# Four changes of order and place in the opening of a paged-attention kernel on eight cores

### Which function is being tuned?

```python
x = x + einsum('bsi,boi->bso', x, L0_weight[id0])      # 512x512 chosen per row
x = x + einsum('bij,bkj->bik', x, L1_weight[id1])      # 512x512 chosen per row
# attention: 32 query heads, 8 key heads, D = 128, 512 cached keys in 16 pages of 32, 128 new keys
q, k, v = x @ Wq.T, x @ Wk.T, x @ Wv.T
q = rope(rmsnorm(q, q_norm_w), pos); k = rope(rmsnorm(k, k_norm_w), pos)
k_all = concat([k_cache[block_table], k]); v_all = concat([v_cache[block_table], v])
probs = softmax(where(valid, q @ k_all.T * SCALE, -1e30))
x = x + (probs @ v_all) @ Wo.T
x = x + (x @ W.T + b) + ((x @ A[id3]) @ Bm[id3]) * 2.0
```

### What does the change do?

- GpSimd no longer waits for layer 0 before it issues the first pair's cache gathers; they follow the weight gathers at once.
- In step -1 TensorE turns group 0's cached keys right after the new keys' projection, ahead of both halves of the queries. VectorE's order there becomes: low part of the cached keys, rotation of the first half of the queries, rotation of the new keys.
- In the rotation of queries, the product with the cosine goes to PSUM (ps_o) for groups 0 and 1 too; before, these two groups wrote it to qrot in SBUF, and the sum then had both operands in SBUF.
- Group 2's cached keys are turned (TensorE) and evicted (ScalarE) in step 1 and no longer at the end of step 0.

```diff
@@ gpsimd
-            pool.wait_ge(l0_done, KC)
             gather_caches(LC)
@@ scalar, n == 0
                     exp(3)
-                    keys_high(2)
                     new_value_high()
@@ scalar, n == 1
                         queries_high(1, 1)
+                        keys_high(2)
                         wq_high(3, 0)
@@ vector, query_rotation
-                    q_cos = rot if g < EARLY else by_head(ps_o[:, :])
+                    q_cos = by_head(ps_o[:, q_heads(g, part)])
                     nc.vector.tensor_tensor(q_cos, q, table(0, 0, D, at), ALU.mult)
...
                     nc.vector.tensor_tensor(rot, q_cos, turned, ALU.add).then_inc(q_rot, 1)
@@ vector, n == -1
+                    keys_low()
+                    query_rotation(0)
                     key_rotation()
-                    query_rotation(0)
-                    keys_low()
                     queries_low(0)
@@ tensor, queries()
                         last.then_inc(q_done, 1)
-                        if n == -1 and part == 0:
-                            cached_keys(0)
@@ tensor, n == -1
                     new_keys()
+                    cached_keys(0)
                     queries()
@@ tensor, n == 0
                     new_key_turn()
-                    cached_keys(2)
@@ tensor, n > 0
                     if n == 1:
                         queries_turn(1, 1)
-                    elif has(1):
+                    if has(1):
                         cached_keys(n + 1)
```

### Where does the old version spend its time?

How to read it: one execution, slowest core, us unless ns; L and a number is a source line. 1 busy time by engine, 2 the same in 40 slices (tenths; PEclk the granted TensorE clock), 3 DMA queues, 4 the chain that set the end, 5 groups by cost and what they waited for, 6 DMA issues and landing times.

```text
span 182.8 us, 3012 instructions; the slowest of 8 cores (177.8 to 182.8 us)
## 1 busy us (share of the span) xinstructions
PE 168.3 (92%) x990; PEld 147.3 (81%) x990; DVE 140.9 (77%) x317; ACT 125.4 (69%) x292; POOL 98.9 (54%) x102
## 2 busy tenths in 40 slices
PE   5969748995988999999999999999999999999993
PEld 5969636893966789888888888898889887878983
DVE  2261443679998999799969987997999499788942
ACT  2040204584879969986998798879868877889420
POOL 6604506445724992589068808461754446948860
PEclk9999996997899999999999999999999999999999
DMA  2996946999773296638574935363437312400001
GB/s 32 295 288 175 298 160 194 265 318 361 237 238 114 51 307 221 196 122 229 147 229 149 233 107 205 115 187 126 145 118 221 125 43 66 111 0 0 4 0 57
DMA packets 9023, 29.67 MB, mean 162 GB/s; under 512 B 1392, under 2 KB 1776, under 8 KB 9008
## 3 DMA queue, kind: packets, MB, share of 16 engines
q1 hardware_dynamic: 7056, 22.99, 41.2%
q0 software_dynamic: 1952, 6.49, 12.4%
HBM read 29.21 MB, written 0.26 MB: 161 GB/s over the span
## 4 chain that ended last, share of the span: by engine, by line
PE 64%; DVE 12%; DMA 9%; ACT 6%; issue 4%; POOL 3%; DVEq 0%; ACTq 0%
PE ps_t L1094 7%; PE ps_a L203 7%; PE ps_a L205 7%; PE ps_a L204 7%; PE ps_a L1086 6%; DMA probs<-in_w,rows_at 5%; PE ps_s L203 4%; PE ps_s L205 4%; PE ps_s L204 4%; DMA cache<-in_kv,rows_at 4%; PE ps_o L203 3%; PE ps_o L205 3%; PE ps_o L204 3%; PE ps_t L1024 2%; PE ps_a L1045 2%
## 5 line engine op out<-in xcount | busy, mean ns | idle before, releaser
L516 ACT ACTIVATE probs<-probs,shift 128x640 f32<-128x640 f32 x32 | 26.8, 837 | 8.1 <-DVE shift L759 8.1
L759 DVE CUSTOM_DVE_ANT_0 probs<-ps_s,mask,rq 128x640 f32<-128x640 f32 x32 | 26.8, 877 | 1.7 <-PE ps_s L205 1.7
L670 DVE TENSOR_TENSOR ptl<-ps_t,pth 128x512 fp32r<-128x512 f32 x37 | 24.6, 686 | 3.3 <-ACT pth L468 3.2
L314 POOL TENSOR_TENSOR wol<-ring,woh 128x1024 fp32r<-128x1024 f32 x7 | 21.2, 3024 | 10.2 <-ACT woh L468 10.2
L468 ACT ACTIVATE pth<-ps_t 128x512 fp32r<-128x512 f32 x37 | 21.3, 603 | 4.7 <-PE ps_t L1094 4.7
L314 POOL TENSOR_TENSOR wql<-ring,wqh 128x1024 fp32r<-128x1024 f32 x8 | 19.9, 2482 | 7.6 <-ACT wqh L468 7.6
L1094 PE MATMUL ps_t<-ident,probs 128*128 128x128 f32 x148 | 21.0, 273 | 1.7 <-DVE qtl L670 0.9
L1094 PEld LDWEIGHTS ps_t<-ident,probs 128*128 128x128 f32 x148 | 17.7, 140 | 5.5 <-issue 1.3
L317 POOL DMA_INDIRECT cache<-in_kv,rows_at x16 | 15.8, 988 | 11.2 <-PE ps_a L955 7.7
L203 PE MATMUL ps_s<-kth,qth 128*128 128x384 f32 (+1 forms) x64 | 20.7, 324 | 0.5 <-DVE qtl L670 0.5
L205 PE MATMUL ps_s<-kth,qtl 128*128 128x384 f32 (+1 forms) x64 | 20.3, 318 | 0.0
(11 more groups left out here) (188 smaller groups left out, 450.7 us busy)
## 6 DMA issues: line engine op xcount, KB each, us to landing
ring<-in_pieces SPq DMA_DIRECT2D x42, 512.0 KB, 4.7
x0t<-in_x_t SPq DMA_DIRECT2D x1, 256.0 KB, 4.8
cache<-in_kv,rows_at POOLq DMA_INDIRECT x16, 5.2
b_sb<-in_b SPq DMA_DIRECT2D x1, 256.0 KB, 5.4
out<-x1t SPq DMA_DIRECT2D x2, 128.0 KB, 1.8
qsin<-in_norm_w SPq DMA_DIRECT2D x1, 128.0 KB, 5.3
probs<-in_w,rows_at POOLq DMA_INDIRECT x4, 8.7
tables<-in_inv_freq SPq DMA_DIRECT2D x1, 32.0 KB, 5.6
```

The costliest lines, as they stand in the source:

```text
L314: return pool.tensor_tensor(out_ap, in_ap, hi_ap.bitcast(F32), ALU.subtract).then_inc(s, 1)
L516: nc.scalar.activation(row, row, ACT.Exp, bias=shift[:, par, h:h + 1], scale=-1.0, accum_out=rows[:, par, h:h + 1]).then_inc(exp_done, 1)
L670: return nc.vector.tensor_tensor(out_ap, in_ap, hi_ap.bitcast(F32), ALU.subtract).then_inc(s, 1)
L759: last = nc.vector.tensor_tensor_reduce(probs[:, par, h, :], ps_s[:, at_s:at_s + KEYS], mask[:, :], rq[:, par, h:h + 1], 3.0e38, ALU.add, ...
```

### What were the times without the change?

| what | value |
|---|---|
| time, median of 3 | 183.92 us (183.54 to 184.14) |
| the profiled execution's own time | 184.63 us |
| span of its slowest core (core 5) | 182.8 us; all cores 177.8 to 182.8 |
| TensorE busy | 168.3 us, 92% |
| VectorE busy | 140.9 us, 77% |
| ScalarE busy | 125.4 us, 69% |
| GpSimd busy | 98.9 us, 54% |
| DMA moved | 29.67 MB, mean 162 GB/s |
| GpSimd idle ahead of the first cache gather, released by layer 0's last matmul | 7.7 us |
| weights of layer 0, second half: issue to landing, in the chain of waits | 8.71 us, from 4.83 to 13.54 |
| first cache pair, last gather: issue to landing, in the chain of waits | 6.76 us, from 19.57 to 26.33 |
| eight query matmuls of 128x256, second half of a group, in step 0 (from 39.59) | 1.89 us |
| sum of the rotation for the second half of group 1 (from 45.77) | 0.42 us |
| DMA share from 31 to 37 us, and from 37 to 44 us | 1.01 and 1.05 |

### What did the forecast say?

TensorE was taken to wait for transfers and VectorE in the opening and step 0, with no gap later. Opening 2.7 plus rotation's sum 2.0 minus transfers 0.5 gave 4.2 us, or 179.7 us, range 178.0 to 182.2.

### Did it help?

Change in run time: -0.99%.

The changed kernel takes 182.24 us (median) against 183.59 us for the kernel before: a ratio of 0.9901 (95% interval 0.9875 to 0.9926), or 1.8 us less. On another chip the same pair gave 0.9884 (0.9835 to 0.9933).

A forecast was written before the change was run, and what follows sets the result against it.

The forecast's parts named there:

- what TensorE gains early should reach the end nearly whole: TensorE waits in the opening and step 0, with no gap to speak of later (93.81 us busy in 94.00).
- The opening: Cached keys turned during TensorE's query wait, second half starting at 24.93: 2.0 us, plus clock; 2.0 to 3.4, 2.7 summed.
- counter-case: Early gather shares DMA engines, pushing weights and query pieces back 3 to 4 us: about 185 us; chance of slower 0.06.
- The clock: Opening's eight matmuls, 3.53 us at clock 0.63: less idle before them may keep it up, 1.4 us, counted about half.
- The rotation's sum: Step 0: VectorE's sum takes 2.51 us beside GpSimd's subtraction; one operand in PSUM should free it, 2.0 us.
- The third group's keys: Four transposes and one eviction move from step 0 to step 1, where both engines are full: zero, give or take 0.3.
- The 0.5 us for transfers: Taken off because weight pieces behind the opening move up by less than the sum; DMA queues full from 31 to 44.

### Why the direction was right and the size was not

**Outcome and main cause.** The forecast was 4.2 us (183.9 to 179.7, range 178.0 to 182.2); the change gave 1.8 us, a ratio of 0.9901. The main cause of the gain is the earlier opening: with the rotation product left in SBUF and everything else changed, the kernel still had 0.9926 (0.9895 to 0.9957). The step that failed is that what TensorE gains early should reach the end nearly whole, with 0.5 us taken off for transfers. TensorE began the turn (transposes) of group 0's second half of queries 2.24 us earlier on the mean of eight cores (31.57 to 29.33), but ScalarE began on group 2's second query piece at 37.49 us in both kernels, and waited for pieces of that group on all eight cores (0.37 to 2.58 us) where it had on two.

Why the pieces were late stands in SyncE's order. Its fourth load of the ring waits for group 0's second query piece, and all later loads stand behind it. The earlier cache gathers pushed that piece back, and the fourth load went out at 23.27 us on the mean and not at 20.30. (It was at 22.3 us in a second profile of the changed kernel, and at 19.6 in that of the kernel before with only the product moved to PSUM, whose gathers are as before.) The fifth went out 1.4 us earlier (25.04 to 23.65), and that of group 2's second query piece 1.3 us earlier (26.56 to 25.27), but from 22 to 25 us the DMA engines moved 7 to 119 GB/s where they had moved 160 to 299. From the means (54 and 227 GB/s) that is about 0.5 MB less in these 3 us, an estimate, and as much as one piece of the ring. The piece then took longer to land: about 13.3 us from its issue on the slowest core of the changed kernel, 12.0 on that of before.

With these loads issued once the second layer's weights were in, nothing else changed, no core waited for a piece of group 2. Step 0, here the time from the turn of group 0's second half of queries to the turn of group 2's, took 24.9 us on the mean, against 26.2 and 25.3 in two profiles of the changed kernel. The ratio was 0.9840 (0.9788 to 0.9892): 0.8 to 1.1 us beyond the two measurements of the change (0.9901 and 0.9884). This size rests on different chips with overlapping intervals; the removed waits are seen directly. It is less than half of the 2.4 us that were missing. About 0.7 us more, an estimate, is the rotation's sum, counted at 2.0 us where the mean core lost 1.3 (below); the rest is not split up.

**The opening, 2.0 to 3.4 us, 2.7 in the sum: right in its mechanism.** The cached keys were turned in time, the second half of the queries followed the first at once, and its eight matmuls took 1.89 us on the slowest core and not 3.53. The 2.2 us at the end of the opening are near the forecast on the mean; on the slowest core of each kernel it was 4.1 us (33.52 to 29.43). Of the counter-case, in which the gathers push the weights and the query pieces back by 3 to 4 us, half came true. The weights were not held up in earnest: the first matmul of the new keys moved from 18.75 to 19.01 us. But the second query piece landed about 3.0 us later on the mean. In the opening that cost little (the eight matmuls that meet it took 2.20 us on the slowest core, and the next eight 1.89); it weighs in step 0, through the loads that wait for it.

**The clock: the low stretches moved from the opening to step 0.** The forecast counted about half of 1.4 us for a clock that stays up in the opening, and it did stay up. Before, five of eight cores ran part of the opening at a granted clock below 1, and four part of step 0; after, none did in the opening, but six in step 0. On the slowest core the clock was 0.74 from 37 to 44 and 0.73 from 44 to 50 us, with TensorE busy for 3.40 of the first 7 us. Its two levels are 1.2 and 2.4 GHz; the fastest of the two cores without a low stretch had a span of 176.5 us, this one 179.8. The Trainium skill ("TensorE: Matmul & The Clock Gate", What's actually happening) says that the default state is throttled and that activity releases it; the trace agrees, as on this core the clock of 0.74 stands behind idle times of TensorE of 1.20 and 2.41 us. What the low stretches in step 0 cost was not measured apart from the waits.

**The rotation's sum, 2.0 us: mis-sized.** The term was that VectorE's sum in the rotation of group 1's first half of queries, with both operands in SBUF, is held beside GpSimd's subtraction (the low part of group 2's second query piece), and that one operand in PSUM frees it. It does: the sum took 0.42 or 0.43 us on all cores. But the size was that of the 2.51 us of one core, the slowest. On six others the sum took 1.77 us and on one 0.43, so the mean loss against 0.42 us was 1.3 us (six times 1.35, once 2.09, once nothing, over eight). Further, it was counted as if the opening left it alone. But a late query piece puts GpSimd's subtraction behind the sum, and the sum then is not held in SBUF either: with the product in SBUF and all else changed, the sum was held on one core of eight in one profile and on three in another. Timed beside the changed kernel on one chip, that kernel had 0.9926 and the changed one 0.9884, so the product is worth 0.4% or 0.8 us, with overlapping intervals. In the kernel before, alone, it gave 0.9971 (0.9935 to 1.0006), though its profile had a step 0 shorter by 1.9 us on the mean; TensorE waited up to 3.02 us for the second cache pair there. Of the kernels with the earlier opening, only in that with early loads does the sum meet the subtraction on all eight cores: it took 1.77 to 1.79 us in SBUF (ratio 0.9905, against 0.9840 in PSUM, with overlapping intervals), and the shortest step 0 was 1.34 us longer than in PSUM. The Trainium skill ("GPSIMD Engine Reference", Key points) says that GpSimd shares its SBUF interfaces with VectorE and contends with instructions that have two SBUF inputs. The traces agree: 0.42 us with one operand in PSUM, 1.77 to 2.51 beside the subtraction with both in SBUF.

**The third group's keys, zero: the wrong question.** Group 2's cached keys were moved from step 0 to step 1, and the term compared the work, which is the same in both. It overlooked the wait for data. Put back into step 0 with everything else changed, their turn waited 2.35 to 4.29 us for the second cache pair on six cores. The time was 0.9926 (0.9881 to 0.9972), 0.5 to 0.8 us above the change, a difference that isn't clear of noise. The kernel before shows the same wait at over 1 us on two of its eight cores (3.90 and 1.39 us), but not on the slowest, which was the only one read.

**The 0.5 us for transfers: far too little.** It named the right limit, the full DMA queues from 31 to 44 us. It did not ask what SyncE's next issue hung on: the landing of the first cache pair, which came forward, and in front of it that of group 0's second query piece, which the change itself pushed back by 3.0 us.

**The sum.** On the chip where both were timed, the change without the product gave 0.74% (1.4 us) and the product 0.42% (0.8 us), together 2.1 us, against a forecast of 2.7 - 0.5 = 2.2 and 2.0: about six tenths of the first and four tenths of the second, by ratios whose intervals overlap. Alone in the kernel before, the product gave 0.29% (0.5 us). One more part of the miss lies in the base: all terms were read from the slowest core of one execution of 184.63 us, 1.0 us above the later median.

**Left open.** How the 0.8 to 1.1 us of late pieces split into the wait itself and the clock behind it; where the part of the missing 2.4 us is that neither the loads nor the sum explains; why the product alone, whose profile shows 1.9 us, gave a ratio of only 0.5 us; and why three cores with early loads still took 1.2 us longer in step 0 than the other five (two of them had a low clock there).

### What carries over to other kernels?

When a change lets compute start earlier, list each transfer that the next stage waits for and what its issue hangs on. A transfer that is brought forward can push back another one, and with it every load whose issue waits for that one; here that load went out 3.0 us later, and the DMA engines were nearly idle from 22 to 25 us. Read each term on all cores before summing: the slowest core's stall is the worst sample of it, and another core holds a different one. Two stalls that depend on the same late event don't add, and the way to find it is to undo one with the other fixed.

### What did the runs show of the hardware that was not expected?

By the three cases here, a VectorE instruction with two SBUF operands is not slowed in proportion beside a GpSimd subtraction, but seems held until that one ends. A sum started 0.12 us behind a 2.35 us subtraction took 2.51 us, one started 0.86 us behind it took 1.77, and a subtraction of 1.22 us alone took 3.41 beside one of 2.37 that it started 0.05 us behind; each time the rest of GpSimd's instruction plus its own length, less about 0.14 us. GpSimd's own length stayed at 2.34 to 2.41 us throughout.
